# A graph-attention layer on 8 cores: the last two source tiles in two halves, one stored sum per head for two destination tiles, and another order of the prelude

## The diff under test

`HALVED = 2`: the last two source tiles (62 and 63) are masked in halves of 512 destinations, in four steps: 62 and 63 for the first half, then 62 and 63 for the second. In these steps ScalarE compares two heads and VectorE two. TensorE takes each step as it is ready, with no order by destination tile at the end. The closing has four parts of two destination tiles as before, but the last steps of the loop of VectorE all stand ahead of it.

`SHARED_TILES = 2`: in destination tiles 0 and 1 all four heads have a stored pair of sums each, and the edge products have 132 columns in place of 99; they do not read the fifth plane, which is made for the other six destination tiles only (192 words of four bytes in place of 256). The closing of these two tiles is a shorter one (`attention_4`).

The three lists of the prelude have another order. The number of the heads that ScalarE compares is as before in source tiles 0 to 61. The diff, cut to its core (`closing_steps` counts the signals of the closing; `tile_of` and `nodes_of` give tile and half of a step; `divide` holds the last three operations of `attention`, unchanged):

```diff
@@ -29,21 +29,23 @@
 EARLY_STEPS = 4
 HIGH_LAG = 1
 LOW_LAG = 2
-PART = 2
-LAST_BY_TILE = 4
+HALVED = 2
+PARTS = ((0, 2), (2, 4), (4, 6), (6, 8))
+FIRST_OWN_PART = 1
 CUT = 2.0 ** -6
 EDGE_WORD = 0x38383838
 OWN_HEADS = 1
+SHARED_TILES = 2
 GROUPS = ((0, 1), (1, 2), (2, 4), (4, 8))
-PE_ORDER = "p0 d0 d1 d2 d3 s0 s1 s2 s3 s4 p1 s5 s6 s7 p2 p3 t p4 b p5 p6 p7".split()
-ACT_ORDER = "E p0 d0 d1 d2 d3 c0 p1 c1 p2 c2 p3 e0 p4 p5 e1 h0 p6 h1 p7 q e2 h2 e3 c3 h3".split()
-DVE_ORDER = ("l0 l1 l2 t0 l3 f0 f1 l4 f2 f3 l5 l6 c0 l7 c1 c2 a n0 f4 n1 k0 k1 b t1 f5 g f6 t2 w0 r1 m0 m1 w1 r2 m2 x0 t3 r3 x1 x2 "
-             "w2 c3 m3 n2 w3 n3 k2 k3 x3 f7").split()
+PE_ORDER = "p0 d0 d1 d2 d3 s0 s1 s2 s3 s4 s5 s6 s7 p1 t p2 b p3 p4 p5 p6 p7".split()
+ACT_ORDER = "E p0 d0 d1 d2 d3 c0 p1 c1 p2 e0 p3 c2 p4 e1 h0 p5 h1 p6 p7 c3 q e2 h2 e3 h3".split()
+DVE_ORDER = ("l0 l1 l2 t0 l3 f0 f1 l4 f2 f3 l5 l6 l7 c0 a c1 f4 b t1 f5 g n0 k0 w0 m0 m1 r1 n1 k1 w1 x0 x1 m2 c2 n2 k2 t2 r2 f6 t3 r3 x2 w2 "
+             "c3 n3 k3 m3 w3 x3 f7").split()
 ROW_HEADS = (3, 2, 1, 0)
 EARLY_ROUNDS = 4
 ACT_HEADS = (3, 2, 3, 2, 3, 3, 2, 3)
...
@@ -205,18 +211,29 @@
             return next(g for g, (first, end) in enumerate(GROUPS) if first * CHUNK <= jt < end * CHUNK)
         def act_heads(i):
+            if i >= NT - HALVED:
+                return 2
             return FIRST_HEADS[i] if i < len(FIRST_HEADS) else ACT_HEADS[i % len(ACT_HEADS)]
-        def by_scalar(i):
-
-            return sum(act_heads(j) > 0 for j in range(i + 1))
+        def tile_of(i):
+            return i if i < NT else i - HALVED
+
+        def nodes_of(i):
+
+            if i < NT - HALVED:
+                return slice(0, ND)
+            return slice(0, ND // 2) if i < NT else slice(ND // 2, ND)
         def rows_needed(h):
             return (ROW_HEADS.index(h) + 1) * NH
+        def closing_steps(k):
+
+            return sum(6 if m < FIRST_OWN_PART else 7 for m in range(k))
+
         def part(k):
-            return slice(k * PART, (k + 1) * PART)
+            return slice(*PARTS[k])
         def piece(n):
             return slice(n // 2 * PIECE, (n // 2 + 1) * PIECE), n % 2, val[:, n % VALS, :].rearrange(
...
@@ -364,28 +381,30 @@
             def products(jt, t):
                 slot, nodes = jt % RING, slice(t * P, (t + 1) * P)
-                for h in range(OWN):
+                own = OWN if t >= SHARED_TILES else HEADS
+                for h in range(own):
                     for level in range(2):
                         pe.matmul(ps[:, t, h * HALF:(h + 1) * HALF], masks[:, slot, h, nodes],
                                   feat[:, jt, h, level * HALF:(level + 1) * HALF],
                                   start=jt == 0 and h == 0 and level == 0, stop=False, skip_group_check=True)
-                for h in range(OWN, HEADS):
+                for h in range(own, HEADS):
                     for kind in range(2):
                         first = SHARED + (2 * (h - OWN) + kind) * HALF
                         plane = h + kind * OWN_HEADS
                         pe.matmul(ps[:, t, first:first + HALF], masks[:, slot, plane, nodes], by_level[:, jt, :, kind, h, :],
                                   start=False, stop=False, skip_group_check=True)
                 for level in range(2):
-                    mm = pe.matmul(ps[:, t, ALONE:SHARED], adj8[:, jt % ADJ_RING, nodes], by_level[:, jt, level, 1, 0:OWN, :],
+                    mm = pe.matmul(ps[:, t, own * HALF:own * (HALF + V)], adj8[:, jt % ADJ_RING, nodes],
+                                   by_level[:, jt, level, 1, 0:own, :],
                                    start=False, stop=jt == NT - 1 and level == 1, skip_group_check=True)
                 if jt == NT - 1:
                     mm.then_inc(sums_done, 1)
-                elif t == DT - 1:
+                elif t == DT - 1 and jt < NT - HALVED:
                     mm.then_inc(tile_used, 1)
             def tile_ready(jt):
                 pe.wait_ge(masks_ready, jt + 1)
-                if jt % PIECE == 0:
+                if jt < NT and jt % PIECE == 0:
                     pe.wait_ge(rest_done, 2 * (jt // PIECE) + 2)
                     for g, (first, _) in enumerate(GROUPS):
                         if jt == first * CHUNK:
...
@@ -394,15 +413,10 @@
             pe.wait_ge(hs_copied, NCH)
             pe.wait_ge(prep, 5)
-            for jt in range(NT - LAST_BY_TILE):
-                tile_ready(jt)
-                for t in range(DT):
-                    products(jt, t)
-            for t in range(DT):
-                for jt in range(NT - LAST_BY_TILE, NT):
-                    if t == 0:
-                        tile_ready(jt)
-                    products(jt, t)
+            for i in range(STEPS):
+                tile_ready(i)
+                for t in range(nodes_of(i).start // P, nodes_of(i).stop // P):
+                    products(tile_of(i), t)
         @block.scalar
         def _(act):
...
@@ -411,14 +425,15 @@
                 act.dma_start(att[:, 1:2], att_dst.rearrange("a h (f o) -> (a h f) o", o=1)).then_inc(att_in, 16)
             def compare(i):
+                tile, nodes = tile_of(i), nodes_of(i)
                 if i >= RING:
-                    act.wait_ge(tile_used, i - RING + 1)
-                act.wait_ge(s_ready, group_of(i) + 1)
+                    act.wait_ge(tile_used, tile - RING + 1)
+                act.wait_ge(s_ready, group_of(tile) + 1)
                 if i == 0:
                     act.wait_ge(d_copied, HEADS * NH)
                 for h in range(act_heads(i)):
-                    op = act.activation(masks[:, i % RING, h, :], d_rows[:, h, :], ACT.Relu,
-                                        bias=s_all[:, i, h:h + 1], saturate=False)
+                    op = act.activation(masks[:, tile % RING, h, nodes], d_rows[:, h, nodes], ACT.Relu,
+                                        bias=s_all[:, tile, h:h + 1], saturate=False)
                 op.then_inc(cmp_s, 1)
             def high(n):
...
@@ -507,29 +523,34 @@
             def compare(i):
                 if i >= RING:
-                    dve.wait_ge(tile_used, i - RING + 1)
-                dve.wait_ge(s_ready, group_of(i) + 1)
+                    dve.wait_ge(tile_used, tile_of(i) - RING + 1)
+                dve.wait_ge(s_ready, group_of(tile_of(i)) + 1)
                 for h in range(act_heads(i), HEADS - (i in early)):
                     op = comparison(i, h)
                 op.then_inc(cmp_v, 1)
+            def words_of(i):
+                return slice(nodes_of(i).start // 4, nodes_of(i).stop // 4)
+
             def other_edges(i):
-                slot = i % RING
+                tile, words = tile_of(i), slice(max(words_of(i).start, SHARED_TILES * P // 4), words_of(i).stop)
+                slot, place = tile % RING, tile % ADJ_RING
                 dve.wait_ge(cmp_v, i + 1)
                 if act_heads(i) > OWN:
-                    dve.wait_ge(cmp_s, by_scalar(i))
-                dve.wait_ge(adj_in[i % ADJ_RING], 16 * (i // ADJ_RING + 1))
-                dve.scalar_tensor_tensor(out=mask_words[:, slot, HEADS:HEADS + OWN_HEADS, :],
-                                         in0=mask_words[:, slot, OWN:HEADS, :], scalar=EDGE_WORD,
-                                         in1=adj_words[:, i % ADJ_RING, :, :].to_broadcast([P, OWN_HEADS, ND // 4]), op0=ALU.bitwise_xor,
+                    dve.wait_ge(cmp_s, i + 1)
+                dve.wait_ge(adj_in[place], 16 * (tile // ADJ_RING + 1))
+                dve.scalar_tensor_tensor(out=mask_words[:, slot, HEADS:HEADS + OWN_HEADS, words],
+                                         in0=mask_words[:, slot, OWN:HEADS, words], scalar=EDGE_WORD,
+                                         in1=adj_words[:, place, :, words].to_broadcast([P, OWN_HEADS, words.stop - words.start]),
+                                         op0=ALU.bitwise_xor,
                                          op1=ALU.bitwise_and).then_inc(others_ready, 1)
             def keep_edges(i):
-                slot = i % RING
+                slot, place, words = tile_of(i) % RING, tile_of(i) % ADJ_RING, words_of(i)
                 dve.wait_ge(others_ready, i + 1)
-                dve.wait_ge(cmp_s, by_scalar(i))
-                dve.tensor_tensor(mask_words[:, slot, 0:HEADS, :], mask_words[:, slot, 0:HEADS, :],
-                                  adj_words[:, i % ADJ_RING, :, :].to_broadcast([P, HEADS, ND // 4]),
+                dve.wait_ge(cmp_s, i + 1)
+                dve.tensor_tensor(mask_words[:, slot, 0:HEADS, words], mask_words[:, slot, 0:HEADS, words],
+                                  adj_words[:, place, :, words].to_broadcast([P, HEADS, words.stop - words.start]),
                                   ALU.bitwise_and).then_inc(masks_ready, 1)
             def multiply(n):
...
@@ -618,45 +639,64 @@
...
+            def attention_4(k):
+                tiles = part(k)
+                n = tiles.stop - tiles.start
```

(98 more changed lines are left out.)

## What the kernel has to compute

```python
# N = 8192 nodes, 128 features, 4 heads of 32; adj is 0/1 with shape (N, N)
h_prime = (x @ weight.T).reshape(n, heads, f_out)
alpha_src = jnp.sum(h_prime * att_src, axis=-1)
alpha_dst = jnp.sum(h_prime * att_dst, axis=-1)
C = alpha_src[None, :, :] + alpha_dst[:, None, :]
tau = adj_t * jnp.exp(jnp.maximum(0.2 * C, C))
att_weights = tau / jnp.sum(tau, axis=1, keepdims=True)
z = jnp.einsum('mnh,nhf->mhf', adj_t * att_weights, h_prime)
out = layernorm(x + z.reshape(n, heads * f_out) + bias)
```

## Where the time went without the edit

| | |
|---|---|
| time, median of 3 (lowest to highest) | 250.3 us (249.43 to 250.42) |
| the profiled execution's own time | 249.91 us |
| its span on the slowest core; all cores | 247.9 us; 244.1 to 247.9 us |
| busy: TensorE / VectorE / ScalarE / GpSimd | 211.5 / 225.6 / 203.2 / 53.4 us |
| chain that ended last | ScalarE 58%, VectorE 15%, issue 10%, DMA 8%, TensorE 3% |
| first products of the loop over source tiles | about 41 us |
| the last operation on a mask begins | 221.94 us |

### Its profile

The page is one execution under the profiler, slowest core; times in us unless marked ns, Lnnn a source line. Parts: engine busy times, 40 slices in busy tenths (PEclk is TensorE's granted clock), DMA queues, the critical chain, the costliest instruction groups (busy, mean ns, idle before and its releaser), DMA issues.

```text
span 247.9 us, 11676 instructions; the slowest of 8 cores (244.1 to 247.9 us)
## 1 busy us (share of the span) xinstructions
PE 211.5 (85%) x5335; PEld 203.9 (82%) x5335; DVE 225.6 (91%) x366; ACT 203.2 (82%) x226; POOL 53.4 (22%) x93
## 2 busy tenths in 40 slices
PE   0899894698999899999999999899999999939900
PEld 0748783698999899999998999899999999929900
DVE  0789999999999999999999999999999999974880
ACT  2078789796999999999999999999999999970030
POOL 2009500111321111122222123123220000003451
PEclk9999997999999999999999999999999999986975
DMA  5996999978677766767775666657662000000011
GB/s 88 280 329 42 66 83 79 88 109 70 49 61 47 49 47 48 55 53 45 50 54 45 47 52 47 50 46 47 50 46 21 7 3 3 5 0 3 3 47 38
DMA packets 13264, 14.56 MB, mean 59 GB/s; under 512 B 1568, under 2 KB 12192, under 8 KB 13216
## 3 DMA queue, kind: packets, MB, share of 16 engines
q0 software_dynamic: 9216, 8.39, 48.7%
q1 hardware_dynamic: 3712, 5.44, 7.9%
q10 hardware_dynamic: 288, 0.00, 0.1%
HBM read 38.47 MB, written 0.52 MB: 157 GB/s over the span
## 4 chain that ended last, share of the span: by engine, by line
ACT 58%; DVE 15%; issue 10%; DMA 8%; PE 3%; SPq 2%; POOL 1%; POOLq 0%; ACTq 0%; DVEq 0%
ACT masks L420 55%; DMA feat<-in_xT 5%; ACT feat L427 4%; DMA adj<-in_adj 3%; DVE val L537 2%; DVE masks L531 2%; DVE feat L544 2%; PE ps L369 2%; SPq L240 1%; DVE masks L498 1%; DVE feat L575 1%; DVE masks L522 1%; PE ps L379 1%; DVE feat L571 1%; DVE stats L667 1%
## 5 line engine op out<-in xcount | busy, mean ns | idle before, releaser
L369 PE MATMUL ps<-feat,masks 128*128 128x66 f16 x3072 | 179.8, 195 | 11.2 <-DVE masks L531 5.1
L420 ACT ACTIVATE masks<-d_rows,s_all 128x1024 fp8e4<-128x1024 f32 x162 | 170.2, 1139 | 0.1
L369 PEld LDWEIGHTS ps<-feat,masks 128*128 128x128 fp8e4 x3072 | 140.3, 99 | 13.2 <-DVE masks L531 6.8
L379 PE MATMUL ps<-feat,adj 128*128 128x99 f16 x1024 | 131.6, 210 | 3.7 <-issue 3.7
L376 PE MATMUL ps<-feat,masks 128*128 128x66 f16 x1024 | 116.8, 195 | 0.0
L531 DVE TENSOR_TENSOR masks<-masks,adj 128x1024 uint32<-128x1024 uint32 x64 | 77.7, 1216 | 1.7 <-ACT masks L420 1.7
L274 POOL DMA_DIRECT2D adj<-in_adj x64 | 42.8, 672 | 138.8 <-PE ps L379 122.8
L379 PEld LDWEIGHTS ps<-feat,adj 128*128 128x128 fp8e4 x1024 | 66.0, 97 | 4.1 <-issue 4.1
L498 DVE TENSOR_SCALAR masks<-d_rows,s_all 128x1024 fp8e4<-128x1024 f32 x94 | 68.0, 747 | 0.1
L376 PEld LDWEIGHTS ps<-feat,masks 128*128 128x128 fp8e4 x1024 | 67.6, 99 | 0.1
L522 DVE SCALAR_TENSOR_TENSOR masks<-masks,adj 128x256 uint32<-128x256 uint32 x64 | 26.9, 420 | 0.6 <-DMA adj<-in_adj 0.5
(11 more groups left out here) (66 smaller groups left out, 49.8 us busy)
## 6 DMA issues: line engine op xcount, KB each, us to landing
adj<-in_adj POOLq DMA_DIRECT2D x64, 128.0 KB, 4.7
feat<-in_xT SPq DMA_DIRECT2D x8, 512.0 KB, 10.7
xb<-in_x_own SPq DMA_DIRECT2D x1, 512.0 KB, 5.9
out_rows<-hs SPq DMA_DIRECT2D x4, 128.0 KB, 1.8
w_nat<-in_w_nat SPq DMA_DIRECT2D x1, 64.0 KB, 2.5
w_ext<-in_w_t SPq DMA_DIRECT2D x1, 64.0 KB, 3.4
bias_rows<-in_bias SPq DMA_DIRECT2D x1, 64.0 KB, 8.8
att<-in_att_src ACTq DMA_DIRECT2D x1, 0.5 KB, 2.8
```

The lines of the kernel that those rows point to most:

```text
L369: pe.matmul(ps[:, t, h * HALF:(h + 1) * HALF], masks[:, slot, h, nodes], feat[:, jt, h, level * HALF:(level + 1) * HALF], start=jt == 0 an ...
L379: mm = pe.matmul(ps[:, t, ALONE:SHARED], adj8[:, jt % ADJ_RING, nodes], by_level[:, jt, level, 1, 0:OWN, :], start=False, stop=jt == NT - ...
L420: op = act.activation(masks[:, i % RING, h, :], d_rows[:, h, :], ACT.Relu, bias=s_all[:, i, h:h + 1], saturate=False)
```

## Expected

It took three engines as balanced in the loop and TensorE's wait for the last four masked tiles as bounding the end: 250.3 - 4 - 0.8 - 0.6 = 244.9 us; predicted 244.8 us, 242.3 to 247.8 in 8 cases of 10.

## Measured

Change in run time: +0.89%.

| | before | changed |
|---|---|---|
| median of 12 runs each (lowest to highest) | 250.64 us (249.43 to 251.88) | 252.71 us (251.04 to 254.73) |
| ratio to before, 95% interval | | 1.0089 (1.0061 to 1.0117) |
| profiled execution: its own time, span | 249.91, 247.9 us | 251.04, 249.3 us |
| spans of the eight cores in it | 244.1 to 247.9 us | 244.1 to 249.3 us |

The change made the kernel about 0.9% slower; 244.8 us, 2.2% faster, had been forecast, and the range ended at 247.8 us. The fastest core is where it was, at 244.1 us; the slowest moved out, and it sets the time.

What follows compares the result with a forecast made beforehand.

Steps and rivals of the forecast that it cites:

- What bounds the end: Ending: TensorE no longer waits for four masked tiles; closing starts at about 222.5 in place of 226.5 us, minus 4 us.
- The waits and the shorter first part: Closing: VectorE's 0.81 us wait at 229.97 goes; first part loses a reduction and two small operations, minus 0.6 us.
- The loop and the prelude: Before the ending: VectorE about 5 us less, ScalarE's 5.3 us wait for val perhaps partly regained; together counted as nothing.
- The wider edge products: Loop: 256 edge products widened from 99 to 132 columns, about 4 us more on TensorE, not counted in the sum.
- The rival way: Prelude starts TensorE's products some 3 us later, widened products add 4 us, closing later: about 252 us; chance of slower 0.04.

## Review

### Why the prediction was wrong

The main cause of the measured outcome is this: closing now starts only 10.9 us after TensorE takes up source tile 59, where 5.7 us were enough before, and TensorE comes late to that tile, most of all because it waits for its own instructions. Every 128 products it needs a block of 16 KB, the block queues behind data loads, and where it lands late TensorE stands still without a semaphore to wait for. These stops, counted between source tiles 4 and 59, last 0.2 to 2.0 us each in the changed kernel and come to 0.5 to 7.8 us on its eight cores (in other versions one lasted up to 5.6 us). The core with 0.5 us starts closing 0.3 us after its last mask, the one with 7.8 us 5.8 us after it, and the slowest core sets the time.

The kernel before had even more stops, 8.0 us per core on average against 3.6 us, but its ending hid them: only 80 products followed tile 59 ahead of the first closing, in place of 220, and on seven of eight cores TensorE waited 0.4 to 4.9 us for the last masks anyway. With the adjacency loads halved from tile 16 on and nothing else altered, the changed kernel took 0.9896 of the time before in place of 1.0089, and its stops after tile 4 vanished. With the low level of the edge products left out in 28 of the 64 source tiles, about 11 us less work for TensorE, it took 0.9892; the same cut in the kernel before (there about 10 us) changed nothing (1.0014).

Point by point:

- *What bounds the end.* That the old ending leaves TensorE waiting for four masked tiles, and that this wait can be taken away, was right as a mechanism on most cores; on one of the eight TensorE waited for nothing there. That closing would then start at 222.5 us, worth 4 us, is the step that failed. On the slowest core it started at 229.05 us, 2.6 us later than before; on a core with 0.8 us of stops at 223.65 us. The forecast took TensorE's pace of one window (2.87 us a tile) and set the first sums at 222 us without asking where TensorE stood: on the slowest core before, it took up tile 59 only at 214.7 us, and three whole tiles, one half and a quarter more at that pace already end at 225.4 us, with no stop at all. On the other cores it took up tile 59 anywhere from 214.0 to 219.9 us, while masks ended at 221.4 to 223.5 us. That spread was the warning. Nor could VectorE start at 222.5 us, as it closes only after its last mask, and on the slowest core before that one ended at 223.17 us (221.94 + 1.23). With the 0.3 us that closing follows it by, and nothing counted for loop and prelude, the most there was to win here is 3.0 us of the 4; with the adjacency loads halved the kernel gained 2.6 us in all.
- *The slowest core.* One core was taken for all. Averaged over the runs compared, the slowest core stood 1.9 us above the median core before (248.2 and 246.3 us), 2.8 us in the changed kernel (251.0 and 248.2), and 0.7 us with the adjacency loads halved (245.7 and 245.0).
- *The waits and the shorter first part*, 1.4 us together, nearly held: the closing took 1.15 us less from its first operation to the end.
- *The loop and the prelude, counted as nothing.* This missed too. The new prelude starts TensorE's loop earlier (at 37.1 us against 41.0 on the slowest cores) but has tile 4 masked about 1.2 us later, and ScalarE, which is never idle from about 60 us on, carries that to the end. With the old lists back in, tile 4 is masked 1.6 us and ScalarE done about 1.8 us sooner, and the ratio was 1.0027 in place of 1.0089, or about 1.005 with one execution counted that stands apart. Of the 4.5 us saved on VectorE, 2.2 us became longer waits for ScalarE (1.7 to 3.9 us). The wider edge products cost TensorE 3.6 us (256 of them start 59.8 ns apart in place of 45.8 ns). They were named and then counted as nothing, in the sentence that calls TensorE the new limit; with the sums stored as before, and so the narrow products back, the changed kernel took 0.9973.
- *The rival way*, 252 us by a later start of the products and the wider edge products, came out near the measured 252.71 us, in part by luck. The wider products were part of it; TensorE's loop, though, starts earlier, and the larger part, the late instruction blocks, wasn't in it.

The parts don't add up. The halves and the new ending alone took 1.0213, with the new prelude 0.9973, with the new way of storing the sums (the wider products) 1.0027, with both 1.0089. For the new prelude the traces show a reason: with the old one, TensorE runs from source tile 2 to product 384 of the loop (in tile 4) nearly without a wait, and gets there at about 56 us, while the core's own rows of x (512 KB, from 49 us until 53 to 58 us) and adjacency tiles load; it stands 3.7 us on average. With the new one the load begins about 2 us sooner, TensorE waits 0.6 to 2.5 us for tile 4's mask on the way, and stands 0.7 us at product 384. Holding that one load back until 60 tiles are masked brought the halves alone from 1.0213 to 0.9978. Why the wider products help beside the old prelude and hurt beside the new one stays open: later stops are 6.0 and 2.2 us on average without and with them beside the old prelude, but these are eight cores of one execution each, and which blocks come late depends on how they fall between loads.

### What to carry to other kernels

Before a wait at the end is taken away, count the work that the new order puts ahead of the first closing, and look at how late the engine behind it already is, on every core: an ending that waits for another engine hides all that was lost upstream, and its removal hands over the worst core's loss, not the mean. Look for stops without a semaphore at even distances in instructions; here they were instruction blocks that came late behind loads, and a large load placed in the busiest stretch (512 KB at 50 us, in the version with the halves alone) cost 2.3% by that alone while no engine waited for its data. Parts of a change that shift the phase between loads and blocks can't be added up; measure them together.

### What the runs showed of the hardware

- A load that nobody waits for held up TensorE through the instruction queue: in the version with the halves alone one stop lasted 5.6 us, and only one block came between 49 and 62 us, against three with the load moved away.
- TensorE went on 1.2 to 1.6 us after a late block had landed, in all 39 stops of the changed kernel.
- With the DMA engines' share at 0.69, TensorE did 1379 products in 50 us at full granted clock; at 0.36 it did 1411.
- The old ending cost TensorE clock as well. The windows of TensorE on the slowest core before, 220 to 230 us, after it had mostly stood idle from 218 us on (length, busy, clock, DMA):

```profile
220.00:222.00 2.00, 0.52 (x10) 0.79 0.00 0
222.00:224.00 2.00, 0.78 (x14) 0.50 0.00 0
224.00:226.00 2.00, 2.00 (x38) 0.50 0.03 8
226.00:228.00 2.00, 2.00 (x37) 0.50 0.00 0
228.00:230.00 2.00, 2.00 (x63) 1.00 0.00 0
```

The granted clock fell to 0.50, the level of 1.2 GHz, and TensorE did 38 products in 2 us in place of 63; on core 1, where it stood idle for only about 1.3 us, the clock stayed at 1.00. In the changed kernel it stayed at 1.00 from 215 us to the end of the products. The new ending did win that back, and lost more.
